# A hybrid transformer block on eight cores: states made by three engines, keys transposed early, and layer norms started tile by tile

**Profiler page.** One profiled execution on the slowest core, in us unless ns is written; L12 is line 12 of the kernel. 1 busy time (PEld: TensorE's weight loads), 2 busy tenths in 40 slices (PEclk: granted clock), 3 DMA queues, 4 the chain that ended last, 5 costly groups with the idle time before them and its releaser, 6 DMA issues.

```text
span 103.2 us, 2204 instructions; the slowest of 8 cores (100.4 to 103.2 us)
## 1 busy us (share of the span) xinstructions
PE 92.5 (90%) x878; PEld 80.6 (78%) x878; DVE 71.6 (69%) x170; ACT 47.7 (46%) x112; POOL 38.9 (38%) x38
## 2 busy tenths in 40 slices
PE   0996897999998976999999798999999999999990
PEld 0444696889666954998999685899999999899980
DVE  0495597895999799628998986396999368353301
ACT  4025989998502212046754033486499501334000
POOL 7002684738459960026556980100194000000000
PEclk9999999999999999589999999999999999999999
DMA  2889999981003000000000002000000000000011
GB/s 33 221 239 274 324 357 282 338 320 52 3 0 111 0 0 0 6 0 0 0 0 0 0 6 51 0 0 0 10 0 0 0 6 0 0 0 6 0 51 51
DMA packets 3034, 7.08 MB, mean 69 GB/s; under 512 B 464, under 2 KB 1360, under 8 KB 2768
## 3 DMA queue, kind: packets, MB, share of 16 engines
q1 hardware_dynamic: 3024, 6.94, 21.6%
HBM read 6.54 MB, written 0.26 MB: 66 GB/s over the span
## 4 chain that ended last, share of the span: by engine, by line
PE 54%; DVE 28%; DMA 7%; issue 4%; ACT 3%; SPq 2%; DVEq 0%
DMA qkv_f<-wqkv 7%; PE bank L1034 4%; PE quad L1459 4%; PE bank L1035 4%; PE bank L1036 4%; PE bank L1050 4%; DVE attending L293 4%; PE quad L1430 3%; DVE lora_r L771 2%; DVE xn L720 2%; PE quad L1201 2%; DVE stats L878 2%; DVE dn_f L791 2%; PE quad L1283 2%; PE quad L1034 2%
## 5 line engine op out<-in xcount | busy, mean ns | idle before, releaser
L1034 PE MATMUL bank<-dn_hi,h_hi 128*128 128x256 f32 x40 | 11.6, 291 | 0.0
L1035 PE MATMUL bank<-dn_hi,h_lows 128*128 128x256 f32 x40 | 11.3, 281 | 0.0
L1036 PE MATMUL bank<-dn_lo,h_hi 128*128 128x256 f32 x40 | 11.2, 281 | 0.0
L599 ACT ACTIVATE h_hi<-quad 128x512 fp32r<-128x512 f32 x10 | 5.9, 599 | 9.6 <-PE quad L1076 5.3
L356 DVE SCALAR_TENSOR_TENSOR h_lows<-quad,h_hi 128x512 fp32r<-128x512 f32 x10 | 6.8, 685 | 4.1 <-ACT h_hi L599 4.1
L1050 PE MATMUL bank<-cst 128*128 128x128 f32 (+1 forms) x62 | 9.0, 285 | 0.0
L406 POOL TENSOR_TENSOR qkv_lo<-qkv_f,qkv_hi 128x256 fp32r<-128x256 f32 x6 | 5.3, 908 | 9.6 <-ACT qkv_hi L510 6.7
L1050 PEld LDWEIGHTS bank<-cst 128*128 128x128 f32 x62 | 7.7, 191 | 0.8 <-issue 0.5
L451 POOL TENSOR_TENSOR up_lo<-up_f,up_hi 128x512 fp32r<-128x512 f32 x4 | 5.1, 1288 | 8.0 <-ACT up_hi L573 8.0
L293 DVE TENSOR_TENSOR attending<-quad,decay 128x512 f32<-128x512 f32 x12 | 7.6, 682 | 0.4 <-PE quad L1201 0.4
L486 POOL TENSOR_TENSOR decay<-after,cst 128x512 f32<-128x512 f32 x4 | 4.2, 1089 | 9.4 <-ACT after L667 9.4
(11 more groups left out here) (209 smaller groups left out, 270.9 us busy)
## 6 DMA issues: line engine op xcount, KB each, us to landing
up_f<-up_q SPq DMA_DIRECT2D x1, 1024.0 KB, 11.5
dn_f<-dn_q SPq DMA_DIRECT2D x1, 1024.0 KB, 14.8
qkv_f<-wqkv SPq DMA_DIRECT2D x2, 384.0 KB, 6.6
attending<-lora SPq DMA_DIRECT2D x1, 768.0 KB, 9.1
xin<-x SPq DMA_DIRECT2D x2, 256.0 KB, 3.4
qkv_f<-wb SPq DMA_DIRECT2D x1, 512.0 KB, 6.5
row<-rows SPq DMA_DIRECT2D x1, 448.0 KB, 12.8
cst<-table SPq DMA_DIRECT2D x1, 320.0 KB, 6.6
```

What stands on the lines that cost most here:

```text
L599: act.activation(h_hi[:, ms, cols_], ps, ACT.Relu).then_inc(s[f"h_hi{k}"], 1)
L1034: pe.matmul(ps, a_hi, b_hi, start=start, stop=False)
L1035: pe.matmul(ps, a_lo, b_hi, start=False, stop=False)
L1036: return pe.matmul(ps, a_hi, b_lo, start=False, stop=stop)
```

**Old kernel.**

| what | before |
|---|---|
| time, median of 3 | 105.27 us (104.71 to 105.8) |
| profiled execution, its own time | 105.03 us |
| its span, slowest core (core 6) | 103.2 us; the cores 100.4 to 103.2 us |
| busy in the span | TensorE 92.5 (90%), VectorE 71.6 (69%), ScalarE 47.7 (46%), GpSimd 38.9 (38%) |
| chain that ended last | TensorE 54%, VectorE 28%, DMA 7%, issue 4%, ScalarE 3% |
| TensorE busy in 25 to 30, 30 to 35, 35 to 40, 40 to 45 us | 4.69, 4.59, 4.42, 4.15 us; granted clock 1.00, 1.00, 1.00, 0.66 |
| TensorE busy in 55 to 60, 60 to 65 us | 4.23, 4.56 us |
| GpSimd busy in 55 to 60 us | 4.89 us |
| GpSimd, one low part of 128x256 (`qkv_lo`) | 908 ns mean |

**Reference program.**

```python
x = x + lightning_attention(layernorm(x)) # (4, 512, 256), 16 heads of 16, chunks with decays
x = x + ffn(layernorm(x))                 # 4-bit weights plus LoRA, hidden 1024
x = x + random_feature_attention(layernorm(x))  # rope, sin/cos features, 8 kv heads
x = x + ffn(layernorm(x))                 # the same weights

def lightning_attention(h):
    q, k, v = split(h @ Wqkv + bqkv)
    # per chunk:
    scores = einsum('bhid,bhjd->bhij', qb, kb) * intra_decay
    o = einsum('bhij,bhjd->bhid', scores, vb) + einsum('bhid,bhde->bhie', qb * q_decay, S)
    S = blk_decay * S + einsum('bhjd,bhje->bhde', kb * k_decay, vb)
    return o @ Wout + bout

def ffn(h):
    w_up = (q_up - 7.5) * scale_up          # w_down likewise
    y = relu(h @ w_up + b_up + h @ A_up @ B_up)
    return y @ w_down + b_down + y @ A_dn @ B_dn
```

**Modification.** The first projection of the keys goes by weight half over all tokens, with the casts of x ahead of those of the weights. The keys are transposed and decayed ahead of the first part of the dequantisation. VectorE keeps the seven first steps of the states; ScalarE multiplies by the block decay and GpSimd adds or masks the rest. The output projection of attention writes to other banks and goes by half of the heads. Norm 1o starts as soon as its residual is there, and GpSimd's work is held back until norms 1, 1o and 2 are written. Norm 2 is done a tile at a time. Norm 3's second tile is centred and scaled by ScalarE, and the output projection ahead of it finishes one tile before the other. Counts of dummy products change in five places.

The diff, with declarations of names left out:

```diff
@@ -293,7 +294,8 @@
-WARM_START, WARM_LAST = 2, 13
+LN_ALL = 36
+WARM_START, WARM_LAST = 2, 9
@@ -330,9 +332,9 @@
-TILES_NORMALISED = [2, 4, 6, 7, 9, 11]
...
-A_OUT = (O[0], O[1], O[0])
+TILES_NORMALISED = [2, 4, 6, 7, 8, 9, 11]
...
+A_OUT = (T[0], T[1], O[0])
@@ -424,6 +426,15 @@
+    def bias_to(k, dst, src, c0):
...
+        pool.tensor_tensor(dst, src, row[:, c0:c0 + D].unsqueeze(1).broadcast_to([P, dst.shape[1], D]), ALU.add).then_inc(s[f"xb{k}"], 1)
...
+    pool.wait_ge(s["row_in"], 16)
+    bias_to(0, xbias[:, 0:2, :], xin[:, 0:2, :], W_BOUT)
+    pool.wait_ge(s["x_in2"], 16)
+    bias_to(0, xbias[:, 2:3, :], xin[:, SLOTS:SLOTS + 1, :], W_BOUT)
@@ -433,18 +444,13 @@
                        q_decay[:, :, 0:64].unsqueeze(2).broadcast_to([P, KT, 2, 64]), ALU.mult).then_inc(s["q_dec"], 1)
-    pool.wait_ge(s["row_in"], 16)
-    pool.wait_ge(s["state_chain"], STATE_STEPS)
...
-    def bias_to(k, dst, src, c0):
...
-        pool.tensor_tensor(dst, src, row[:, c0:c0 + D].unsqueeze(1).broadcast_to([P, dst.shape[1], D]), ALU.add).then_inc(s[f"xb{k}"], 1)
...
+    pool.wait_ge(s["state_aged"], 1)
+    pool.tensor_tensor(state[:, 1], state[:, 1], u_own, ALU.add).then_inc(s["states_made"], 1)
...
     pool.tensor_tensor(out_lo[:], out_f[:], low(out_hi[:]), ALU.subtract).then_inc(s["out_lo"], 1)
-    bias_to(0, xbias[:, 0:2, :], xin[:, 0:2, :], W_BOUT)
-    pool.wait_ge(s["x_in2"], 16)
-    bias_to(0, xbias[:, 2:3, :], xin[:, SLOTS:SLOTS + 1, :], W_BOUT)
+    pool.wait_ge(s["state_aged"], 2)
+    pool.tensor_tensor(state[:, 2], state[:, 2], cst[:, C_BLOCK:C_BLOCK + P].unsqueeze(1).broadcast_to([P, KT, P]),
+                       ALU.mult).then_inc(s["states_made"], 1)
@@ -459,17 +465,22 @@
     up_low(0)
+    pool.wait_ge(s["state_aged"], 3)
+    pool.tensor_tensor(state[:, 3], state[:, 3], u_oth, ALU.add).then_inc(s["states_made"], 1)
...
-    pool.wait_ge(s["x1_ready"], 2)
+    pool.wait_ge(s["xn1"], 2)
...
     up_low(3)
-    for i in range(4):
+    for i in range(3):
         down_low(i)
+    pool.wait_ge(s["xn1o"], 1)
     wb_low(0)
+    down_low(3)
...
     pool.wait_ge(s["x1_ready"], 3)
+    pool.wait_ge(s["xn2"], 2)
@@ -506,14 +517,11 @@
     deviations(1, 2, SLOTS)
-    act.wait_ge(s["qkv_in0"], 16)
-    act.activation(qkv_hi[:, 0, :], qkv_f[:, 0, :], ACT.Copy).then_inc(s["qkv_hi"], 1)
...
         act.activation(xT_hi[:, :, half * 2 * P:(half + 1) * 2 * P], features(T[half]), ACT.Copy).then_inc(s["hi0"], 1)
-        if half == 0:
-            act.wait_ge(s["qkv_in1"], 16)
-            act.activation(qkv_hi[:, 1, :], qkv_f[:, 1, :], ACT.Copy).then_inc(s["qkv_hi"], 1)
+        act.wait_ge(s[f"qkv_in{half}"], 16)
+        act.activation(qkv_hi[:, half, :], qkv_f[:, half, :], ACT.Copy).then_inc(s["qkv_hi"], 1)
@@ -580,6 +588,14 @@
+    def aged(sl):
+        for g in range(KT):
+            ins = act.activation(state[:, sl, g, :], state[:, sl - 1, g, :], ACT.Copy, scale=blk_decay[:, g:g + 1])
+        ins.then_inc(s["state_aged"], 1)
...
+    act.wait_ge(s["state_chain"], STATE_FIRST)
+    aged(1)
+    act.activation(state[:, 2], raw_own, ACT.Copy, scale=cst[:, C_FIRST:C_FIRST + 1]).then_inc(s["state_aged"], 1)
@@ -589,6 +605,8 @@
     attended(1)
+    act.wait_ge(s["states_made"], 2)
+    aged(3)
@@ -615,16 +633,17 @@
     weights_high(6)
+    deviations(3, 2, 3)
...
     weights_high(7)
-    deviations(3, 2, 3)
...
-    act.wait_ge(s["tr1o"], 1)
-    act.activation(xT_hi[:, :, OTH], features(T[0])[:, :, 0:P], ACT.Copy).then_inc(s["hi1o"], 1)
...
     act.activation(wo_hi[:], wo_f[:], ACT.Copy).then_inc(s["wo_hi"], 1)
-    deviations(4, 0, 2)
+    act.wait_ge(s["tr1o"], 1)
+    act.activation(xT_hi[:, :, OTH], features(T[0])[:, :, 0:P], ACT.Copy).then_inc(s["hi1o"], 1)
+    deviations(4, 0, 1)
+    deviations(5, 1, 2)
@@ -681,7 +700,13 @@
         act.activation(mixed_rows(oT_hi, r), MIXED[r][:, 0:P].rearrange("p (a n) -> p a n", n=32), ACT.Copy).then_inc(s["mixed_hi"], 1)
-    deviations(5, 0, 2)
+    deviations(6, 0, 2)
...
+    act.wait_ge(s["mean_neg"], 1)
+    act.activation(xn[:, 1, :], T[1][:, 0:D], ACT.Identity, bias=mean_neg[:]).then_inc(s["centred"], 1)
+    act.wait_ge(s["centred"], 1)
+    act.wait_ge(s["ln_chain"], LN_ALL)
+    act.activation(xn[:, 1, :], xn[:, 1, :], ACT.Copy, scale=rs_y[:, 1:2]).then_inc(s["xn3_act"], 1)
@@ -794,9 +819,6 @@
-    dve.wait_ge(s["up_in"], 16)
-    part(0)
@@ -804,6 +826,8 @@
+    dve.wait_ge(s["up_in"], 16)
+    part(0)
@@ -812,40 +836,14 @@
-    def states_begin():
...
-        dve.wait_ge(s["masks_in"], 16)
...
-        dve.wait_ge(s["lora_lo"], 2)
-        dve.wait_ge(s["u_ready"], SLOTS)
-        st.done(dve.tensor_tensor(u_own, sums(0), blocks, ALU.mult))
-        st.done(dve.tensor_tensor(u_oth, sums(2), blocks, ALU.mult))
...
-    def states_sums():
...
+    def states_sums(pair, u, raw):
...
+        dve.wait_ge(s["u_ready"], 2 * pair + 2)
+        st.done(dve.tensor_tensor(u, sums(2 * pair), blocks, ALU.mult))
...
         for g in range(KT):
-            st.done(dve.scalar_tensor_tensor(out=raw_own[:, g, :], in0=u_own[:, g, :], scalar=blk_decay[:, g:g + 1], in1=sums(1)[:, g, :],
+            st.done(dve.scalar_tensor_tensor(out=raw[:, g, :], in0=u[:, g, :], scalar=blk_decay[:, g:g + 1], in1=sums(2 * pair + 1)[:, g, :],
                                              op0=ALU.mult, op1=ALU.add))
-            st.done(dve.scalar_tensor_tensor(out=raw_oth[:, g, :], in0=u_oth[:, g, :], scalar=blk_decay[:, g:g + 1], in1=sums(3)[:, g, :],
-                                             op0=ALU.mult, op1=ALU.add))
...
-    def states_first():
...
-        st.wait(dve)
-        st.done(dve.scalar_tensor_tensor(out=state[:, 0], in0=raw_oth[:], scalar=cst[:, C_FIRST + 1:C_FIRST + 2], in1=blocks,
-                                         op0=ALU.mult, op1=ALU.mult))
-        st.done(dve.scalar_tensor_tensor(out=state[:, 2], in0=raw_own, scalar=cst[:, C_FIRST:C_FIRST + 1], in1=blocks,
-                                         op0=ALU.mult, op1=ALU.mult))
...
-    def states_second():
...
-        st.wait(dve)
-        for sl, u in ((1, u_own), (3, u_oth)):
-            for g in range(KT):
-                st.done(dve.scalar_tensor_tensor(out=state[:, sl, g, :], in0=state[:, sl - 1, g, :], scalar=blk_decay[:, g:g + 1], in1=u[:, g, :],
-                                                 op0=ALU.mult, op1=ALU.add))
-        assert st.n == STATE_STEPS
@@ -863,10 +861,14 @@
         decayed(i)
-    states_begin()
-    states_sums()
-    states_first()
-    states_second()
+    dve.wait_ge(s["masks_in"], 16)
+    states_sums(0, u_own, raw_own)
+    states_sums(1, u_oth, raw_oth)
+    assert st.n == STATE_SUMS
+    st.wait(dve)
+    st.done(dve.scalar_tensor_tensor(out=state[:, 0], in0=raw_oth[:], scalar=cst[:, C_FIRST + 1:C_FIRST + 2], in1=blocks,
+                                     op0=ALU.mult, op1=ALU.mult))
+    assert st.n == STATE_FIRST
@@ -907,12 +909,16 @@
     residual(2)
-    hidden_rest(dve, "0", 2)
-    part(7)
+    statistics("x1_ready", x1[2], 2, 3)
...
+    def behind_third():
+        hidden_rest(dve, "0", 2)
+        part_scaled(7)
...
+    inverse_std(3, range(2, 3), behind_third)
+    normalise("1o", x1, range(2, 3))
+    part_whole(7)
     hidden_rest(dve, "0", 3)
-    statistics("x1_ready", x1[2], 2, 3)
-    inverse_std(3, range(2, 3))
-    normalise("1o", x1, range(2, 3))
@@ -921,12 +927,22 @@
     split_lo("1o", 1, OTH, features(T[0])[:, :, 0:P])
-    for t in range(2):
+    def second_residual(t):
...
         statistics("x2_ready", x2[:, t, :], t, t + 1)
-    inverse_std(4, range(2))
-    normalise("2", [x2[:, t, :] for t in range(2)], range(2))
+        ln.wait(dve)
+        dve.bn_aggr(mv[:, t, :], stats[:, t, :]).then_inc(s["variances"], 1)
+        dve.wait_ge(s["variances"], TILES_NORMALISED[4 + t])
+        ln.done(dve.tensor_scalar(rs_h[:, t:t + 1], mv[:, t:t + 1, 1], EPS, -0.5, ALU.add, ALU.mult))
...
+    second_residual(0)
+    second_residual(1)
+    for t in range(2):
+        dve.wait_ge(s["sd_ready"], 5 + t)
+        newton(slice(t, t + 1))
+        ln.wait(dve)
+        normalise("2", [x2[:, i, :] for i in range(2)], range(t, t + 1))
@@ -1015,9 +1031,19 @@
         statistics("attn_b_out", x3[t], t, t + 1)
-    inverse_std(5, range(2))
-    normalise("3", x3, range(2))
+        ln.wait(dve)
+        dve.bn_aggr(mv[:, t, :], stats[:, t, :]).then_inc(s["variances"], 1)
+    dve.wait_ge(s["variances"], TILES_NORMALISED[6])
+    ln.done(dve.tensor_scalar(rs_h[:, 0:2], mv[:, 0:2, 1], EPS, -0.5, ALU.add, ALU.mult))
+    dve.tensor_scalar(mean_neg[:], mv[:, 1, 0:1], -1.0, None, ALU.mult).then_inc(s["mean_neg"], 1)
+    dve.wait_ge(s["sd_ready"], 7)
+    newton(slice(0, 2))
+    assert ln.n == LN_ALL, ln.n
+    ln.wait(dve)
+    normalise("3", x3, range(1))
     for t in range(2):
+        if t == 1:
+            dve.wait_ge(s["xn3_act"], 1)
@@ -1153,16 +1179,17 @@
-    for half in range(2):
...
-        pe.wait_ge(s["hi0"], half + 1)
```

(74 more changed lines are left out.)

**Estimate beforehand.** TensorE was taken to bound the kernel, busy 92.5 of 103.2 us, waiting for VectorE chains at four places. Gains of 1.3, 1.0, 0.5 and 0.2 us sum to 3.0, less 0.3 for GpSimd collisions: 102.6 us, range 101.0 to 104.9.

**Effect.** New time over old: 0.945, so faster.

The kernel after takes 99.81 us (99.38 to 101.02), beside 105.5 us for the kernel before in the same rounds: a ratio of 0.945, 95% interval 0.939 to 0.951. On another chip later it took 99.95 us beside 105.18. The forecast was 102.6 us with 101.0 as the lower end, so the change gave about twice what was forecast.

What follows compares the result with a forecast made beforehand.

Steps and rivals of the forecast that it cites:

- The sum: Whole kernel: states 1.3, third tile's norm 1.0, norm 3 0.5 and start 0.2 us give 3.0 us, less 0.3.
- the low clock only as a risk: Up and down products: late low parts leave TensorE idle and at the lower clock; 106.6 us; slower by over 1%: 0.10.
- GpSimd's collisions as a loss of 0.3 us: GpSimd: collisions were expected to take 0.3 us off the 3.0 us gain.
- starting the third tile's norm early with GpSimd held back, and norm 2 by tile: Third tile's norm: tile about 3 us earlier, but TensorE is idle little there, so 1.0 us counted.
- the condition that the forecast named: Third tile's norm: the tile comes about 3 us earlier if started at once and with GpSimd held back.
- the 1.34 and the 4.89: Third tile's norm before: normalised tile written in a 1.34 us step while GpSimd is busy 4.89 of 5 us.
- the forecast's rival: Weights' low parts late for first up and down products, 2 us for each, 106.6 us; slower by over 1%: 0.10.
- The start: 0.2 us forecast: First chain, ended by the weights' loads: new order of casts and keys ahead of first weight part give 0.2 us.
- The states: 1.3 us forecast: Ahead of the decays of scores: 1.57 us of VectorE steps leave the path; 1.3 us counted as other waits come nearer.
- the 1.57 us: VectorE's states: 1.16 us of state steps and 0.41 us of masked state 2 leave the path.
- Norm 3: 0.5 us forecast: Norm 3: four fewer dummy products give 0.89 us at most; norm shrinks by half a normalisation, so 0.5 us.

Runs made afterwards that it cites:

- The edits undone one at a time: Kernel after: GpSimd waits removed 102.08 us, old order of casts 101.65, state steps back on VectorE 100.92, keys after weights 100.38, norm 1's added dummies removed 100.29.
- its two halves taken out: Kernel after with the old order of casts and first projection: 101.65 us; kernel after with the first weight part ahead of the keys' transposes and decays: 100.38 us.

**Why the prediction was wrong: right direction, half the size.**

The change took 5.7 us off (105.5 to 99.81 us), and 2.7 us were forecast; on another chip later it took 5.2 off (105.18 to 99.95). By the spans of the cores, 4.2 of the 5.2 us are a shorter chain on every core (the median core at full clock went from 101.3 to 97.1 us): VectorE's work ahead of TensorE got shorter, above all the states (1.6 us) and the norms 1 and 2 (1.3 us). The other 1.0 us is that the slowest of eight cores came nearer to the median one; some 0.6 of it, by experiment, because cores no longer fall to a lower clock. The second part of the chain's gain hangs on GpSimd waiting for the norms: without these waits the kernel after takes 102.08 us instead of 99.95.

Of the 3.0 us that the forecast missed, 1.0 is the slowest core, 0.7 the collisions with GpSimd, and 0.7 the remaining stages together (states 0.3, start 0.2, last stage 0.4, less 0.2 at norm 3). The last 0.5 us is the difference between the two chips' comparisons and has no known place.

**The step that failed most: the slowest core was taken for the usual one.** The sum followed one core's chain and put the difference between the cores at nothing. The metric is the slowest of eight. Before, that was 103.0 us against 101.3 us of the median core at full clock, because a fifth of the spans (32 of 160) had a stretch at a lower clock; such cores took 102.7 us. In the profiled execution the stretch lay behind norm 1, at half clock, after TensorE was busy 4.57 of 6 us. After, no span of 64 had it, and the slowest was 0.7 us above the median: 1.0 us of gain that the forecast did not count. It knew the low clock only as a risk. TensorE's new order around norm 1, put alone into the kernel before, took the share of low-clock spans from 32 in 160 to 1 in 48 and 0.6 us off the time; for the other 0.4 us no run has a cause alone. The kernel after does not need the four dummy products in that order: without them no span of 32 fell. Whether the kernel before would need them was not run. What decides which core falls is open: in the same trace another core was busy 4.56 of the same 6 us and kept the full clock.

The Trainium skill, page "TensorE: Matmul & The Clock Gate", section "What's actually happening", says that the gate passes half of the clock's pulses when TensorE has been less busy. The traces agree where the clock fell: granted clock 0.56 over the 3 us behind the waits of norm 1, and 0.58 in the 3 us behind a start in which TensorE was busy 3.46 of 6 us.

**The second: GpSimd's collisions as a loss of 0.3 us.** The forecast took 0.3 us off its sum for collisions on GpSimd. The sign was wrong: in the norms the change takes collisions away, and the stage from norm 1's residual to the third tile's is 0.4 us shorter, where the sum had nothing. One step of norm 1 gives most of it: 0.60 us beside a GpSimd addition before, 0.23 to 0.27 after. Without the waits this stage takes 15.15 us, as in the kernel before (15.1). GpSimd's 128x512 subtractions and additions stretch VectorE's small steps on operands in SBUF, one of them from 0.16 us to 1.15. In the kernel before, norm 1 and the third tile's norm met GpSimd's work (a normalisation of 1.34 us that takes 0.41 elsewhere, with GpSimd busy 4.89 of 5 us), and norm 2's steps took their 0.16 to 0.17 us beside an idle GpSimd.

For starting the third tile's norm early with GpSimd held back, and norm 2 by tile, the forecast had 1.0 us, and the stage up to norm 2's high part is 0.9 us shorter. This was right, and it hangs on the condition that the forecast named. With the waits removed the two stages from norm 1's residual to the high part of norm 2 take 28.5 us, against 27.9 in the kernel before and 26.6 in the kernel after: as everything ahead of norm 2 starts earlier, norm 2 now meets GpSimd's work. The forecast quoted the 1.34 and the 4.89 for the third tile and did not ask which norm would collide next, nor what norm 1 would gain.

Collisions of the kind that it feared do occur elsewhere. VectorE's step that makes state 0 took 0.49 us on every core of before and 0.59 to 1.02 in the kernel after, beside GpSimd's multiply for the queries; a wait of 0.3 to 0.6 us for TensorE's values behind it takes this up on most cores, where step and wait are 1.17 us together however long the step is. The low parts came late too, as the forecast's rival said, by 0.9 us at the down products instead of 2, with and without the waits, and the clock stayed at 1.00.

The Trainium skill, page "GPSIMD Engine Reference", section "Key points", says that GpSimd shares its SBUF interfaces with VectorE and that the contention hits VectorE instructions with two SBUF inputs or in a 2-port mode. The traces agree: the stretched steps read two SBUF operands or go from SBUF to SBUF, while VectorE's subtraction with one operand in PSUM took its usual 0.68 us in the midst of a GpSimd subtraction.

**The start: 0.2 us forecast.** Alone in the kernel before it gives 0.7 us (104.38 against 105.06). Its order of casts put back in the kernel after costs 1.7 us (101.65), of which 0.4 us is on the median core; the rest goes with a lower clock in 7 of 32 spans, which in the one of them that was traced lies at the start. The forecast read the order of casts as a matter of which transfer lands last, and not of what TensorE does meanwhile. My theory after the result, that the start alone gives 2 us, was wrong too.

**The states: 1.3 us forecast, 1.6 measured.** The reasoning held for the steps that leave VectorE: 1.57 us off VectorE, and 1.0 us more with the steps put back (100.92 us), since VectorE now waits 0.3 to 0.6 us for the first values. One reading was off and changed nothing: 28.33 us is where the masked state 2 ends, and state 0 is there at 27.91; the 1.57 us from 27.92 to 29.49 stand. GpSimd's part was in time, as forecast. The sums by pair, which start behind two slots instead of four, were not read from the diff; 0.6 us is what is left for them and for TensorE's order.

**Norm 3: 0.5 us forecast, 0.3 measured.** The dummy products are off the chain, but the gain was put too high. The last stage is 0.4 us shorter in the traces, for which no run gives a reason.

The edits undone one at a time cost 2.1, 1.7, 1.0, 0.4 and 0.3 us, 5.5 us together; that this comes close to the whole is no proof that each has this share on the way up, as the start shows (0.7 us put in alone; 1.7 and 0.4 us with its two halves taken out).

**What to carry to other kernels.**

Where VectorE has a chain of short steps on operands in SBUF, look at the same instruction elsewhere in the trace: if it is several times longer beside GpSimd, try a wait that moves GpSimd's work behind the chain. Here these waits were worth 2.1 us, and starting the chain early without them lost 0.6 us. After such a change look again, as another step of the chain may now meet GpSimd. For a time set by the slowest of several cores, tabulate span and granted clock of every core first: here a stretch at a lower clock in a fifth of the spans set the time in 16 of 20 executions. A semaphore wait added to an engine with slack can be a gain: TensorE waited 0.9 us for GpSimd's last low part with the waits and without them.

**What the runs showed of the hardware.**

- A VectorE step of 128x1 with two SBUF operands that began 0.15 us behind a GpSimd subtraction of 128x512 took 1.15 us instead of 0.16, and ended with it. Over all eight cores it took 1.15 us with the overlap and 0.16 without. A step with one of its two operands in PSUM was not stretched (0.68 us in both cases).
- The same instructions on eight cores fall to a lower clock on some cores (0.50 where it was traced) and not on others: 32 of 160 spans, 1.4 us longer each (102.7 against 101.3 us). In the kernel after it was none of 64. TensorE's busy share ahead does not separate them: between 36 and 42 us of the profiled execution two cores with 4.57 and 4.71 us fell, and four with 4.56 to 4.70 us at the same point of their work did not.
- With all eight cores busy, the granted clock was 1.00 in every 5 us window of the profiled core of after but the last one.
